# Each engine passes a semaphore wait once for each value: a three-layer transformer block on eight cores

### What is the reference?

```python
def ffn(x):                      # x: [4, 1024, 128]
    h = rms(x, n1_w)
    q, k, v = rms(heads(h @ wq.T), qn_w), rms(heads(h @ wk.T), kn_w), heads(h @ wv.T)   # 16 heads of 8
    x = x + zero_first_32(softmax(causal(q @ k.T * 8 ** -0.5)) @ v @ wo.T)
    xf = rms(x, n2_w)
    wts = top2_of_4(softmax(xf @ gate_w.T))
    return x + zero_first_32(sum(wts[e] * expert[e](xf) for e in range(4)))

x = x + 0.5 * ffn(layernorm(x))
x = x + attention(layernorm(x))  # 16 heads, 4 KV heads, ALiBi, no mask
x = x + 0.5 * ffn(layernorm(x))
```

### What does the change do?

Every wait on a value of a semaphore goes through an object of its engine, which notes the highest value waited for. A wait for that value or a lower one is not issued. Nothing else differs; the orders of steps are the same. SyncE keeps its waits as they were.

```diff
+class Waits:
+    def __init__(self, engine):
+        self.engine, self.passed = engine, {}
+
+    def wait_ge(self, name, sems, value):
+        if self.passed.get(name, 0) < value:
+            self.passed[name] = value
+            self.engine.wait_ge(sems[name], value)
...
             def _(pe):
+                pe_waits = Waits(pe)
...
                         reader = [e for e in inside[old] if e in "sv"][-1]
-                        pe.wait_ge(sm[SIGNALS.get((reader, old[0]), OTHERS[reader])], nth[reader, old])
+                        pe_waits.wait_ge(SIGNALS.get((reader, old[0]), OTHERS[reader]), sm, nth[reader, old])
...
-                        pe.wait_ge(sm[f"d_max{NTH_UNIT[l, u, g] % 2}"], turned[l, u, g])
+                        pe_waits.wait_ge(f"d_max{NTH_UNIT[l, u, g] % 2}", sm, turned[l, u, g])
                         to = ring_slot(s)
...
-                        pe.wait_ge(sm["s_exp"], latest("s", score_steps(l, u, g, kt)))
+                        pe_waits.wait_ge("s_exp", sm, latest("s", score_steps(l, u, g, kt)))
                         if ("g", ("diag", l, u, g, kt)) in nth:
-                            pe.wait_ge(sm["g_diag"], nth["g", ("diag", l, u, g, kt)])
+                            pe_waits.wait_ge("g_diag", sm, nth["g", ("diag", l, u, g, kt)])
                         for c in chunks_over(l, (kt, 1)):
-                            pe.wait_ge(sm["s_work"], nth["s", ("p_v", l, c)])
+                            pe_waits.wait_ge("s_work", sm, nth["s", ("p_v", l, c)])
                         if NTH_UNIT[l, u, g] >= 2:
-                            pe.wait_ge(sm["s_evac"], nth["s", ("evac",) + SEQ[NTH_UNIT[l, u, g] - 2]])
-                        pe.wait_ge(sm["v_ones"], 1)
+                            pe_waits.wait_ge("s_evac", sm, nth["s", ("evac",) + SEQ[NTH_UNIT[l, u, g] - 2]])
+                        pe_waits.wait_ge("v_ones", sm, 1)
...
```

More of the change, by code:

```diff
@@ L735, in _ @@
                         if not stacks_seen:
-                            pe.wait_ge(sm["v_zero"], 2)
+                            pe_waits.wait_ge("v_zero", sm, 2)
                             for e in range(2):
-                                pe.wait_ge(sm[f"d_keys{e}"], 16)
-                                pe.wait_ge(sm[f"d_rows{e}"], 16)
+                                pe_waits.wait_ge(f"d_keys{e}", sm, 16)
+                                pe_waits.wait_ge(f"d_rows{e}", sm, 16)
                         for c in chunks_over(l, (position(l, a), 1)) + chunks_over(l, (lo // P, (hi - lo) // P)):
@@ L742, in _ @@
                                 stacks_seen.add((l, c))
-                                pe.wait_ge(sm[f"d_stack{l}{c}"], stacked[l, c])
+                                pe_waits.wait_ge(f"d_stack{l}{c}", sm, stacked[l, c])
                         if UNITS[l][u][4] == 1:
-                            pe.wait_ge(sm[f"d_max{NTH_UNIT[l, u - 1, g] % 2}"], turned[l, u - 1, g])
+                            pe_waits.wait_ge(f"d_max{NTH_UNIT[l, u - 1, g] % 2}", sm, turned[l, u - 1, g])
                         to = ring_slot(s)
@@ L803, in _ @@
                         to = ring_slot(s)
-                        pe.wait_ge(sm["g_draw"], 1)
-                        pe.wait_ge(sm["v_norm"], nth["v", ("p_norm", l, c)])
+                        pe_waits.wait_ge("g_draw", sm, 1)
+                        pe_waits.wait_ge("v_norm", sm, nth["v", ("p_norm", l, c)])
                         turn_tiles(to, PREP[l][c][1], lambda t: HN[:, t, :]).then_inc(sm["t_work"], 1)
@@ L819, in _ @@
                         to = ring_slot(s)
-                        pe.wait_ge(sm["v_early" if is_ffn(l) else "v_late"], 1)
-                        pe.wait_ge(sm["s_work"], nth["s", ("p_turn", l, c)])
+                        pe_waits.wait_ge("v_early" if is_ffn(l) else "v_late", sm, 1)
+                        pe_waits.wait_ge("s_work", sm, nth["s", ("p_turn", l, c)])
                         for t in range(PREP[l][c][1]):
@@ L829, in _ @@
                         to = ring_slot(s)
-                        pe.wait_ge(sm["d_heads"], 16)
-                        pe.wait_ge(sm["g_square"], latest("g", [("p_square", l, c, w) for w in range(2)]))
+                        pe_waits.wait_ge("d_heads", sm, 16)
+                        pe_waits.wait_ge("g_square", sm, latest("g", [("p_square", l, c, w) for w in range(2)]))
                         for w in range(2):
@@ L851, in _ @@
                         to = ring_slot(s)
-                        pe.wait_ge(sm["v_ring"], latest("v", [("out", l, u, g) for u in range(len(UNITS[l])) for g in range(G)
+                        pe_waits.wait_ge("v_ring", sm, latest("v", [("out", l, u, g) for u in range(len(UNITS[l])) for g in range(G)
                                                               if meet(UNITS[l][u][:2], (lo, n)) and UNITS[l][u][4] != 0]))
@@ L858, in _ @@
                         to, width = ring_slot(s), D - c0
-                        pe.wait_ge(sm["v_late"], 1)
-                        pe.wait_ge(sm["s_work"], nth["s", ("m_aturn", l, c)])
+                        pe_waits.wait_ge("v_late", sm, 1)
+                        pe_waits.wait_ge("s_work", sm, nth["s", ("m_aturn", l, c)])
                         for t in range(DONE[l][c][1]):
@@ L872, in _ @@
                         to = ring_slot(s)
-                        pe.wait_ge(sm["v_late"], 1)
-                        pe.wait_ge(sm["s_work"], nth["s", ("m_yturn", l, c)])
+                        pe_waits.wait_ge("v_late", sm, 1)
+                        pe_waits.wait_ge("s_work", sm, nth["s", ("m_yturn", l, c)])
                         for t in range(DONE[l][c][1]):
@@ L899, in _ @@
                         to = ring_slot(s)
-                        pe.wait_ge(sm["s_gelu"], latest("s", [("m_gelu", l, c, k) for k in range(3)]))
-                        pe.wait_ge(sm["v_work"], latest("v", [("m_up", l, c, "e1u", k) for k in range(2)]))
+                        pe_waits.wait_ge("s_gelu", sm, latest("s", [("m_gelu", l, c, k) for k in range(3)]))
+                        pe_waits.wait_ge("v_work", sm, latest("v", [("m_up", l, c, "e1u", k) for k in range(2)]))
                         for e, hidden in enumerate((m.H0, m.H1, m.A3, m.B2)):
@@ L909, in _ @@
             def _(act):
+                act_waits = Waits(act)
                 def copy_work(s, to, src, scale=1.0):
-                    act.wait_ge(sm["t_work"], nth["t", s])
+                    act_waits.wait_ge("t_work", sm, nth["t", s])
                     act.activation(to, src, ACT.Copy, scale=scale).then_inc(sm["s_work"], 1)
@@ L919, in _ @@
                         if old:
-                            act.wait_ge(sm["t_values"], nth["t", ("values",) + old])
-                        act.wait_ge(sm["t_scores"], nth["t", s])
+                            act_waits.wait_ge("t_values", sm, nth["t", ("values",) + old])
+                        act_waits.wait_ge("t_scores", sm, nth["t", s])
                         act.activation(exps(l, u, g, kt)[:, j:j + many, :],
@@ L926, in _ @@
                         i = NTH_UNIT[l, u, g]
-                        act.wait_ge(sm["t_values"], nth["t", ("values", l, u, g, pieces(l, u)[-1][0])])
+                        act_waits.wait_ge("t_values", sm, nth["t", ("values", l, u, g, pieces(l, u)[-1][0])])
                         if i >= 2:
-                            act.wait_ge(sm["t_ring"], nth["t", ("out",) + SEQ[i - 2]])
+                            act_waits.wait_ge("t_ring", sm, nth["t", ("out",) + SEQ[i - 2]])
                         act.activation(OT[:, i % 2, 0:UNITS[l][u][1] * P], sums_bank(l, u, g), ACT.Copy).then_inc(sm["s_evac"], 1)
@@ L951, in _ @@
                             u = len(UNITS[l - 2]) - 1
-                            act.wait_ge(sm["t_values"], nth["t", ("values", l - 2, u, G - 1, pieces(l - 2, u)[-1][0])])
+                            act_waits.wait_ge("t_values", sm, nth["t", ("values", l - 2, u, G - 1, pieces(l - 2, u)[-1][0])])
                         heads = V[:, l % 2, lo:lo + n, 0:H * VW].rearrange("p t (h c) -> p t h c", c=VW)[:, :, :, 0:HD]
@@ L1004, in _ @@
                         n = DONE[l][c][1] * P
-                        act.wait_ge(sm["v_work"], latest("v", [("m_up", l, c) + u for u in LEVEL_UPS[level]]))
+                        act_waits.wait_ge("v_work", sm, latest("v", [("m_up", l, c) + u for u in LEVEL_UPS[level]]))
                         hidden = m.LEVELS[level][:, :, 0:n]
@@ L1010, in _ @@
             def _(dve):
+                dve_waits = Waits(dve)
                 chain = [0]
@@ L1016, in link @@
                     ins.then_inc(sm["v_chain"], 1)
-                    dve.wait_ge(sm["v_chain"], chain[0])
+                    dve_waits.wait_ge("v_chain", sm, chain[0])
                 for s in order["v"]:
@@ L1029, in _ @@
                     elif s[0] == "w_early":
-                        dve.wait_ge(sm["d_vectors"], 16)
-                        dve.wait_ge(sm["d_w_early"], 16)
```

(41 more changed lines are left out.)

118 lines of the change are left out of this document (59 added, 59 removed).

### What did one profiled run look like?

How to read it: one execution, slowest core, us unless ns; L and a number is a source line. 1 busy time by engine, 2 the same in 40 slices (tenths; PEclk the granted TensorE clock), 3 DMA queues, 4 the chain that set the end, 5 groups by cost and what they waited for, 6 DMA issues and landing times.

```text
span 673.0 us, 14468 instructions; the slowest of 8 cores (664.7 to 673.0 us)
## 1 busy us (share of the span) xinstructions
PE 563.8 (84%) x4616; PEld 304.3 (45%) x4616; DVE 461.2 (69%) x1124; ACT 389.9 (58%) x719; POOL 141.2 (21%) x375
## 2 busy tenths in 40 slices
PE   2769739999999992589889999999998189899765
PEld 1644325656556651244323334445454045566544
DVE  6329719978879613599769888998861198686343
ACT  1315426587596880166657777667698048558621
POOL 6225302311214302021200010012132034231010
PEclk9978959999999996699979999999999599999969
DMA  8341520000000205021300000000003511100000
GB/s 170 109 113 36 136 48 2 4 1 2 2 2 27 72 7 99 22 67 30 89 9 2 3 2 2 3 3 3 2 3 99 108 37 45 31 5 2 10 1 8
DMA packets 36560, 23.84 MB, mean 35 GB/s; under 512 B 5400, under 2 KB 35336, under 8 KB 36360
## 3 DMA queue, kind: packets, MB, share of 16 engines
q1 hardware_dynamic: 36488, 22.92, 14.2%
HBM read 13.58 MB, written 8.91 MB: 33 GB/s over the span
## 4 chain that ended last, share of the span: by engine, by line
PE 67%; DMA 11%; DVE 6%; SPq 6%; issue 4%; POOL 3%; ACT 2%; POOLq 0%; DVEq 0%; ACTq 0%
PE PS L792 17%; PE PS L772 17%; PE PS L749 15%; PE PS L895 8%; DMA QS<-scratch_parts 7%; SPq L1419 3%; DVE NM L1042 3%; PE PS L727 2%; PE PS L904 2%; DMA scratch_parts<-PARTS 1%; DMA QS<-CTS 1%; PE PS L752 1%; PE PS L835 1%; SPq L1401 1%; SPq L1414 1%
## 5 line engine op out<-in xcount | busy, mean ns | idle before, releaser
L1042 DVE TENSOR_REDUCE NM<-PS 128x1 f32<-128x512 f32 (+1 forms) x544 | 312.7, 632 | 86.8 <-PE PS L752 47.0
L922 ACT ACTIVATE EXPS<-PS 128x512 f32<-128x512 f32 x496 | 270.5, 603 | 116.9 <-PE PS L772 114.0
L749 PE MATMUL PS<-KZ,QS 128*128 128x512 bf16 (+1 forms) x544 | 181.2, 376 | 46.9 <-DMA QS<-scratch_parts 27.5
L772 PE MATMUL PS<-QS,KZ 128*128 128x256 bf16 (+2 forms) x992 | 192.6, 276 | 18.7 <-DMA QS<-CTS 15.6
L792 PE MATMUL PS<-EXPS,V 128*32 128x256 f32 (+2 forms) x1984 | 155.8, 391 | 0.7 <-ACT EXPS L922 0.7
L772 PEld LDWEIGHTS PS<-QS,KZ 128*128 128x128 bf16 x992 | 76.1, 98 | 130.1 <-issue 88.1
L749 PEld LDWEIGHTS PS<-KZ,QS 128*128 128x128 bf16 x544 | 54.2, 101 | 97.4 <-issue 37.9
L895 PE MATMUL PS<-HID,W 128*128 128x256 f32 x228 | 61.7, 415 | 5.2 <-ACT HID L1007 5.0
L792 PEld LDWEIGHTS PS<-EXPS,V 128*32 128x32 f32 x1984 | 40.6, 108 | 54.1 <-issue 29.3
L1317 POOL CAST CT<-NM 128x8 bf16<-128x8 f32 (+2 forms) x44 | 8.5, 192 | 247.9 <-DVE NM L1053 124.8
L1303 POOL TENSOR_SCALAR_AFFINE_SELECT EXPS<-EXPS 128x512 f32<-128x512 f32 x48 | 30.3, 636 | 106.0 <-ACT EXPS L922 87.8
(11 more groups left out here) (116 smaller groups left out, 472.7 us busy)
## 6 DMA issues: line engine op xcount, KB each, us to landing
KZ<-scratch_parts SPq DMA_DIRECT2D x16, 192.0 KB
scratch_parts<-PARTS SPq DMA_DIRECT2D x15, 192.0 KB, 2.3
QS<-scratch_parts SPq DMA_DIRECT2D x14, 192.0 KB
scratch_parts<-PARTS SPq DMA_DIRECT2D x18, 128.0 KB, 2.7
W<-weights SPq DMA_DIRECT2D x1, 2050.0 KB, 14.7
QS<-query_rows SPq DMA_DIRECT2D x6, 256.0 KB, 10.0
KZ<-scratch_parts SPq DMA_DIRECT2D x4, 384.0 KB
scratch_parts<-PARTS SPq DMA_DIRECT2D x3, 384.0 KB, 2.9
```

Source lines behind the costliest of these rows:

```text
L749: last = pe.matmul(to[:, 0:hi - lo], QS[:, h // 2, a * P:(a + 1) * P], KZ[:, h % 2, h // 2, lo:hi], start=True, stop=not tail)
L772: last = pe.matmul(to[:, k * n * P:(k + 1) * n * P], KZ[:, h % 2, h // 2, kt * P:(kt + 1) * P], QS[:, h // 2, lo * P:(lo + n) * P], start= ...
L922: act.activation(exps(l, u, g, kt)[:, j:j + many, :], ring_bank(s, many * n).rearrange("p (j n) -> p j n", j=many), ACT.Exp).then_inc(sm[" ...
L1042: dve.tensor_reduce(NM[:, i % 2, (lo - k0 * P) // BANK, a - a0, j:j + 1], ring_bank(s, hi - lo), AXX, ALU.max, negate=True).then_inc(sm["v ...
```

### How long did it take before?

| | |
|---|---|
| median of 2 runs | 675.64 us (675.26 to 676.01) |
| the profiled execution | 674.7 us, span 673.0 us on the slowest core |
| spans of the eight cores | 664.7 to 673.0 us |
| mean granted TensorE clock of the cores | 0.918 to 0.947 |
| instructions in the profile of that core | 14468 |

### What was predicted before the run?

The prediction took TensorE in the three attention stretches as the bound; waits of 25, 6 and 9 us made 40 us of sequencer time, 60% of it, 24 us, coming off the span: 651.5 us, between 638 and 669.

### Faster or slower?

Faster: a run takes 0.66% less time than it did.

The kernel with the change takes 670.35 us (median of 27 runs), the one before 674.95 us (26 runs): ratio 0.9934, 95% interval 0.9918 to 0.9951. It is faster by 0.7%, 4.5 us, where 24 us were forecast and 638 to 669 us was the range. A few executions of either kernel were slower at a lower granted clock (up to 736 and 712 us), and the ratios compare the others.

A forecast was written before the change was run, and what follows sets the result against it.

The forecast's parts named there:

- What bounds the kernel: Three long attention stretches: TensorE busy 93 to 100% near full clock, VectorE 77 to 86%; the change acts there.
- What a wait costs: TensorE's values steps: 0.10 us more than score steps for four or five waits; one-query-tile score steps: 0.11 us over 0.21.
- The sum: TensorE's values and score steps: 40 us of sequencer time together, of which 24 us was taken as shorter span.
- 25 us for the 248 values steps: TensorE's 1984 values matmuls, as 248 steps, at 0.10 us of waits each: 25 us.
- 6 us for 56 narrow score steps: TensorE's 56 score groups after a narrow values group, at 0.11 us of waits each: 6 us.
- 9 us for the other score steps: TensorE's other 440 score steps, waits mostly hidden, at an estimated 0.02 us each: 9 us.
- the 60%: Share of the 40 us of TensorE sequencer time taken to become shorter span: 24 us.
- the next bound: VectorE, needing 60 of 70 us in 430 to 500 us, becomes the bound there and limits the gain.
- The other side: Ways to miss the forecast: slower through idle joins between layers, 0.02; a gain under 2%, within 2% given 0.28.
- a gain below 2%: At values steps the exposed 0.10 us is semaphore latency the remaining wait still pays: 668 us; within 2%, chance 0.28.
- The other case: TensorE idles longer at layer joins and returns at a lower clock: 8 us lost, 684 us, chance 0.02.

### Why was the prediction wrong?

**The main cause.** The change makes the kernel 0.7% faster (670.35 us, ratio 0.9934), and the gain comes from shorter handoffs on ScalarE and VectorE, by 60 and 68 ns where they stood waiting, not from time saved on TensorE. With the waits left out on TensorE alone the ratio was 0.9996 (0.9975 to 1.0018); with them left out on all the others 0.9955 (0.9937 to 0.9973). The handoffs at the exponentials and the row maxima are shown to give about half of the gain; that the other half comes from the same shortening at other steps is likely from the traces, and not shown by a run.

**What bounds the kernel: right, and it did not help.** The prediction said that TensorE is busy 93 to 100% of the time in the three attention stretches, and it is. But 4413 of 4615 distances between matmul starts stayed within 15 ns. The mistake was to take that bound for one that the waits touch.

**What a wait costs: the step that failed.** The prediction took the 0.10 us by which a values step (the product of exponentials and V) starts later than the columns ahead of it ask for, 0.31 us against the 0.21 between a max step and a score step, as the price of its four or five waits. It charged 0.11 us more to the waits of a score step with one query tile; but that distance, too, lies between the score step and the values step behind it, so it was the same 0.10 us, counted a second time. In a gauge, matmuls put on TensorE behind the kernel's last step with no wait at all, a 512-column matmul in the 128*128 shape stands 0.32 us ahead of a group in the 128*32 shape and 0.22 us ahead of one in its own shape. The array changes its shape at each of these places, and the two that were compared differed in shape as well as in waits. After the change both distances are what they were (0.32 and 0.33 us).

**The sum: zero within the error.** It had 25 us for the 248 values steps, 6 us for 56 narrow score steps and 9 us for the other score steps, 40 us in all, of which 60%, 24 us, were to show in the span. All of it was time of TensorE, and with TensorE's waits alone left out the kernel gained at most 1.7 us (the lower end of the interval). The terms and the 60% were not measured one by one. The sequencer of TensorE runs ahead of the array, 3.7 us in the gauge, and there up to three standalone waits a matmul of 216 ns left the pace as it was, while there was lead. Four more satisfied waits a step (3094 more standalone instructions) did cost 42 us, so the waits are not free without limit; the kernel before had 1346 standalone ones, and doing without 1164 of these brought nothing.

**What was not looked for.** ScalarE and VectorE are off the bound by busy time (58% and 69%), and the prediction put the waits that they pass at nothing, without a reason; VectorE came in only as the next bound. But both stand in the loop in which TensorE waits for a bank or for exponentials. In the kernel before, TensorE's weight loads waited for the exponentials 20.3 us in all (74 times) and for the maxima 14.8 us (45 times):

```profile
PEld PS L792 <- ACT EXPS L922: 20.3, 74, 0.8
PEld PS L749 <- DVE NM L1042: 14.8, 45, 0.8
```

In the kernel before, the first of two waits in the source rides on the instruction, and the second, the real one, stands as an instruction of its own. When only the order of the two was turned round at the exponentials and the maxima, all 14468 instructions kept, the exponential began 309 ns after its matmul instead of 369, the maximum 417 instead of 485, and the kernel took 0.9965 (0.9945 to 0.9985) of its time. With the satisfied wait put back at these two places in the changed kernel the 369 and 485 ns were back, and of the gain of 0.66% 0.29% was left. That fits the Trainium skill, "Perfetto Trace Analysis", section "Per-engine timelines": an instruction of these engines waits in a hardware queue while the sequencer goes on, and a sequencer-only instruction holds the sequencer while it waits, so that what follows is fetched and decoded only then. The trace shows the 60 and 68 ns, not which stage they pass in.

**The other side.** The prediction gave a gain below 2%, 668 us, a chance of 0.28, if the 0.10 us were a semaphore's latency that the one wait left still pays. The size of the gain came out near that, by luck, as the reason was wrong: the gauge shows the 0.10 us with no wait at all. The other case, a slower kernel through idle time and a lower clock at the joins of layers, did not come: the mean granted clock is 0.918 to 0.948 after and 0.918 to 0.947 before.

### What carries over to other kernels?

The repeated waits of this kernel cost nothing that could be measured on TensorE, whose sequencer runs ahead of its work. What cost time was a wait that really holds ScalarE or VectorE and stands as an instruction of its own. So look at which of several waits rides on the instruction, and put the one that comes last in time there, before counting waits; here it was the first in the source that rode. Turning two waits round gave about half of what leaving out 2230 instructions gave. The kernel after still has 88 exponentials and 42 maxima whose real wait stands alone; both changes together weren't tried. And before a gap between two steps is charged to waits, compare two steps of the same shape with and without them.

### What did the runs show of the hardware?

- A change of the array's shape, 128*128 to 128*32 or 128*24, puts 0.10 us between two groups of matmuls, and the round trip takes 0.24 us (a pair of 0.89 us, where the two groups take 0.22 and 0.43 us). From 128*32 to 128*24 nothing was lost (a pair of both takes 0.54 us, 0.43 of them the 128*32 group, 0.11 two transposes of 128 columns), nor from bf16 to f32 at 128*128 (0.22 us). The kernel has 248 values groups; at 0.24 us each, were each alone between wide groups, an estimated 60 us hang on this, more than the 4.5 us of this change. It wasn't tried.
- A standalone satisfied wait on TensorE shows a duration of 51 ns and takes 105 to 126 ns of its sequencer when one follows another; the sequencer was 3.7 us ahead of the array in the gauge.
- ScalarE starts 60 ns and VectorE 68 ns later behind a standalone wait that really held it than behind one that rides on the instruction. The profile shows 17 and 21 ns for such an instruction, mostly whether it held the engine or not.
